# Own queries behind the last group's first matrices, and own rows made by three engines

## What was changed

Three parts. (1) The folding of the own rows was done by VectorE alone; now GpSimd does the small factors, ScalarE scales the second half of x, and VectorE does the last step, and all who need both wait for `own_made` of 2. (2) TensorE does the up matrices of group 3 first, then the transposes of the own rows (`own_turns`), then the gate matrices of group 3, then the products of the own queries; ScalarE takes u of group 3 out before the queries. (3) Eight transposes are added ahead of `t2(2)`, and the numbers ahead of the parts of the third down product go from 8, 12, 10, 6 to 0, 0, 6, 8.

```diff
--- before.py
+++ after.py
@@ -392,7 +392,7 @@
             sp.wait_ge(wo_done, G)
             home_free("q1")
             home_free("wo")
-            sp.wait_ge(own_made, 1)
+            sp.wait_ge(own_made, 2)
             piece(PARTED)
             sp.wait_ge(pt_done, U)
             home_free("scores")
@@ -488,6 +488,14 @@
             rate3(4, 2); rate2(6); rate2(7); rate4(4, 2); rate3(6, 2); rate4(6, 2)
 
 
+            pool.wait_ge(xn2_made, G)
+            for i in range(SHARERS):
+                nc.gpsimd.tensor_scalar(rates_of_half[i], rates_of_half[i], own[:, i:i + 1], None, ALU.mult)
+                ins = nc.gpsimd.tensor_scalar(shifts_of_half[i], shifts_of_half[i], own[:, i:i + 1], None, ALU.mult)
+            link(ins)
+            nc.gpsimd.tensor_tensor(r_own, *rates_of_half, ALU.add)
+            nc.gpsimd.tensor_tensor(shift_own, *shifts_of_half, ALU.add).then_inc(own_made, 1)
+
             pool.wait_ge(z_done, U)
             pool.wait_ge(base_in, 16)
             nc.gpsimd.tensor_tensor(dbo_r, dbo_r, slot_r, ALU.add).then_inc(base_made, 1)
@@ -585,6 +593,10 @@
                 act.wait_ge(ln4_rate, g + 1)
                 nc.scalar.activation(o[g], x[:, g], ACT.Identity, bias=r4[:, 1, g:g + 1],
                                      scale=r4[:, 0, g:g + 1]).then_inc(xn2_made, 1)
+
+            def own_upper():
+                act.wait_ge(xn2_made, G)
+                nc.scalar.activation(rows_of_half[1], rows_of_half[1], ACT.Copy, scale=own[:, 1:2]).then_inc(xn2_made, 1)
 
             def x2_out(u):
                 act.wait_ge(t2_done, u + 1)
@@ -665,7 +677,7 @@
             ln2_squares(5); ln4_squares(2); ln4_squares(3); slot_exp(0); xn2_out(2); xn2_out(3); pt_out(0)
             ln3_squares(4); ln3_squares(5); x2_out(1); ln2_squares(6); ln2_squares(7); ln4_squares(4)
             ln4_squares(5); ln3_squares(6); ln3_squares(7); xn2_out(4); xn2_out(5); slot_exp(1); x2_out(2)
-            ln4_squares(6); ln4_squares(7); pt_out(1); xn2_out(6); xn2_out(7); slot_exp(2); x2_out(3); pt_out(2)
+            ln4_squares(6); ln4_squares(7); pt_out(1); xn2_out(6); xn2_out(7); own_upper(); slot_exp(2); x2_out(3); pt_out(2)
             slot_exp(3); pt_out(3)
 
 
@@ -676,7 +688,7 @@
             def up_out(g):
                 act.wait_ge(piece_used, used(g, 0))
 
-                act.wait_ge(own_made, 1)
+                act.wait_ge(own_made, 2)
 
                 wait(act, ut_done, g)
                 nc.scalar.copy(u_half[0], bank[0])
@@ -704,12 +716,14 @@
                     ins = nc.scalar.activation(x1o[:, j], x1o[:, j], ACT.Identity, bias=shift_own[:, j:j + 1])
                 ins.then_inc(residual_made, 1)
 
-            def own_queries():
+            def own_parts():
                 act.wait_ge(cq_in, 16)
                 nc.scalar.copy(cq[:, 0], cq_raw).then_inc(cq_split, 1)
                 for k in range(KC):
                     act.wait_ge(xo_t_done, k + 1)
                     nc.scalar.copy(x2o[:, 0, k], bank[6 + k]).then_inc(xo_hi_made, 1)
+
+            def own_queries_out():
                 for m in range(HM):
                     act.wait_ge(qh_done, m + 1)
                     nc.scalar.activation(qh[:, m], bank[6 + m], ACT.Identity, bias=cbq_c[:, m:m + 1]).then_inc(qh_made, 1)
@@ -723,9 +737,9 @@
             down_out(1)
             silu_exp(2)
             own_rows()
-            own_queries()
-
+            own_parts()
             up_out(3)
+            own_queries_out()
             silu_exp(3)
             down_out(2)
             down_out(3)
@@ -973,13 +987,7 @@
 
             def own_rows():
 
-                dve.wait_ge(xn2_made, G)
-                for i in range(SHARERS):
-                    nc.vector.tensor_scalar(rates_of_half[i], rates_of_half[i], own[:, i:i + 1], None, ALU.mult)
-                    nc.vector.tensor_scalar(shifts_of_half[i], shifts_of_half[i], own[:, i:i + 1], None, ALU.mult)
-                link(nc.vector.tensor_scalar(rows_of_half[1], rows_of_half[1], own[:, 1:2], None, ALU.mult))
-                nc.vector.tensor_tensor(r_own, *rates_of_half, ALU.add)
-                nc.vector.tensor_tensor(shift_own, *shifts_of_half, ALU.add)
+                dve.wait_ge(xn2_made, G + 1)
                 nc.vector.scalar_tensor_tensor(out=x1o_words, in0=rows_of_half[0], scalar=own[:, 0:1], in1=rows_of_half[1],
                                                op0=ALU.mult, op1=ALU.add).then_inc(own_made, 1)
 
@@ -1351,7 +1359,7 @@
             out_project(1, 1); spread(2, 0); out_project(1, 2); out_project(1, 3); spread(2, 1); out_project(2, 0)
             spread(2, 2); out_project(2, 1); out_project(2, 2); spread(2, 3); t2(0); out_project(2, 3)
             slot_scores(0); out_project(3, 0); out_project(3, 1); slot_transposes(0); out_project(3, 2); t2(1)
-            out_project(3, 3); slot_scores(1); slot_products(0); t2(2); slot_transposes(1); slot_scores(2)
+            out_project(3, 3); slot_scores(1); slot_products(0); keep_clock(8); t2(2); slot_transposes(1); slot_scores(2)
             slot_products(1); t2(3); slot_transposes(2); slot_scores(3); slot_products(2); slot_transposes(3)
             fade_products(); slot_products_turned()
 
@@ -1389,12 +1397,12 @@
                 pe.wait_ge(piece_in[SLOT_OF[n]], 16 * SLOT_OF[:n + 1].count(SLOT_OF[n]))
                 return slot[SLOT_OF[n]]
 
-            def up_and_gate(g):
+            def up_and_gate(g, sides=(0, 1)):
 
                 wait(pe, y_out, g - 1)
                 wait(pe, slots_made, g)
-                for w, free in ((0, u_out), (1, g_out)):
-                    wait(pe, free, g)
+                for w in sides:
+                    wait(pe, (u_out, g_out)[w], g)
                     for part in range(KC):
                         for n in range(2):
                             mats = weights(g, w, 2 * part + n)
@@ -1448,7 +1456,7 @@
                 wait(pe, slots_made, g + 1)
                 for n in range(4):
                     if g == GROUPS - 2:
-                        keep_clock((8, 12, 10, 6)[n], to=2)
+                        keep_clock((0, 0, 6, 8)[n], to=2)
                     down_part(g, n)
 
             def down_last():
@@ -1466,7 +1474,7 @@
                 pe.wait_ge(slots_made, GROUPS)
                 down_turn(GROUPS - 1)
 
-            def own_queries():
+            def own_turns():
 
                 pe.wait_ge(xo_made, 1)
 
@@ -1475,6 +1483,9 @@
                     for j in range(OJ):
                         ins = nc.tensor.transpose(bank[6 + k][:, j * P:(j + 1) * P], xn2o[:, j, k * P:(k + 1) * P], ident)
                     ins.then_inc(xo_t_done, 1)
+
+            def own_queries():
+
                 pe.wait_ge(xo_lo_made, KC)
                 pe.wait_ge(cq_split, 2)
                 for m in range(HM):
@@ -1492,8 +1503,10 @@
             down(1)
             down_turn(1)
             turn(2)
+            up_and_gate(3, (0,))
+            own_turns()
+            up_and_gate(3, (1,))
             own_queries()
-            up_and_gate(3)
 
             pe.wait_ge(qh_made, HM)
             turn(3)
```

## The computation

```python
x = x + layernorm(attn(layernorm(x)))        # x: 4 x 1024 x 256, a recurrent attention, 8 heads
xn2 = layernorm(x)
o = slot_query + mha(slot_query, xn2, xn2)   # 16 slots
h = layernorm(o) * g + b
y = (silu(h @ W1[e]) * silu(h @ Wg[e])) @ W2[e]      # expert e for slot e: 256 -> 1024 -> 256
o = o + y
q = xn2 @ c_Wq + c_bq                        # the "own queries": 512 rows of each core
x = x + layernorm(mha(q, o, o))              # each row reads the 16 slots
```

## Baseline

| what | number |
|---|---|
| median of 3 runs | 212.31 us (208.28 to 225.84) |
| the profiled execution | 208.34 us, span 206.6 us on the slowest core (201.8 to 206.6) |
| PE, DVE, ACT, POOL busy | 88%, 46%, 39%, 24% |
| chain that ended last | PE 63%, DMA 13%, DVE 10%, ACT 4% |
| DMA | 57.00 MB, mean 276 GB/s |
| PE busy in 150 to 155 us | 0.00 us, granted clock 0.50 |
| DMA share in 150 to 155 us | 0.98 |

### Profiler output for the unedited kernel

How to read it: one execution, slowest core, us unless ns; L and a number is a source line. 1 busy time by engine, 2 the same in 40 slices (tenths; PEclk the granted TensorE clock), 3 DMA queues, 4 the chain that set the end, 5 groups by cost and what they waited for, 6 DMA issues and landing times.

```text
span 206.6 us, 3471 instructions; the slowest of 8 cores (201.8 to 206.6 us)
## 1 busy us (share of the span) xinstructions
PE 181.0 (88%) x1287; PEld 120.7 (58%) x1287; DVE 95.3 (46%) x266; ACT 79.8 (39%) x189; POOL 50.0 (24%) x80
## 2 busy tenths in 40 slices
PE   6879999999999999697899999999408999999990
PEld 4667777777766777475762423525306246567970
DVE  5479935893488996459130322311311023001753
ACT  2289557455575488952202020020731110000741
POOL 1309750488147565410110000000000000000134
PEclk9999999999999999889999999999755899999699
DMA  5999999999996998973998999999999999950003
GB/s 117 284 321 342 335 352 341 335 352 324 322 314 235 301 317 267 286 286 84 255 300 297 317 327 320 343 362 324 339 356 335 346 352 338 292 214 3 0 0 103
DMA packets 11271, 57.00 MB, mean 276 GB/s; under 512 B 1212, under 2 KB 3006, under 8 KB 5366
## 3 DMA queue, kind: packets, MB, share of 16 engines
q1 hardware_dynamic: 11254, 56.78, 83.6%
HBM read 56.25 MB, written 0.52 MB: 275 GB/s over the span
## 4 chain that ended last, share of the span: by engine, by line
PE 63%; DMA 13%; DVE 10%; ACT 4%; SPq 4%; issue 3%; POOL 1%; ACTq 0%; DVEq 0%; POOLq 0%
PE bank L1160 15%; PE bank L1404 13%; DMA cq_raw<-in_c_wq 8%; DMA st.dwkt<-in_d_wkt 5%; PE bank L1432 5%; PE bank L1249 5%; PE bank L1332 5%; PE bank L1272 3%; PE bank L1417 2%; PE bank L1230 2%; ACT scores.p L602 1%; PE bank L1526 1%; PE bank L1205 1%; SPq L340 1%; SPq L337 1%
## 5 line engine op out<-in xcount | busy, mean ns | idle before, releaser
L1404 PE MATMUL bank<-slots,small 128*1 128x512 f32 x248 | 27.5, 592 | 0.0
L500 POOL TENSOR_TENSOR vb<-small,cst 128x128 f32<-128x128 f32 x2 | 0.8, 408 | 84.3 <-ACT small L750 84.3
L1404 PEld LDWEIGHTS bank<-slots,small 128*1 128x1 f32 x248 | 6.0, 83 | 18.8 <-issue 18.5
L1249 PE MATMUL bank<-wo,q 128*128 128x256 f32 x64 | 16.5, 388 | 0.2 <-DVE q L865 0.2
L1039 DVE COPY spare<-bank 128x512 f32<-128x512 f32 x4 | 2.8, 692 | 29.7 <-PE bank L1404 29.7
L1432 PE MATMUL bank<-slots,small 128*1 128x256 f32 x256 | 15.4, 379 | 0.0
L1332 PE MATMUL bank<-cst 128*128 128x128 f32 x112 | 15.1, 277 | 0.0
L427 POOL TENSOR_TENSOR small<-small 128x2 f32<-128x2 f32 (+1 forms) x17 | 12.0, 705 | 12.0 <-DVE small L798 7.3
L1160 PE MATMUL bank<-xt,wq 128*128 128x512 f32 (+1 forms) x60 | 12.7, 349 | 1.9 <-DVE wq L816 1.9
L459 POOL TENSOR_TENSOR q<-q,st 128x256 f32<-128x256 f32 (+1 forms) x12 | 11.5, 955 | 11.7 <-DVE st L858 11.6
L1332 PEld LDWEIGHTS bank<-cst 128*128 128x128 f32 x112 | 12.4, 143 | 3.1 <-issue 3.1
(11 more groups left out here) (233 smaller groups left out, 348.4 us busy)
## 6 DMA issues: line engine op xcount, KB each, us to landing
slots<-in_experts SPq DMA_DIRECT2D x46, 1024.0 KB, 18.9
x<-in_x SPq DMA_DIRECT2D x4, 256.0 KB, 8.1
slots<-in_experts SPq DMA_DIRECT2D x2, 512.0 KB, 30.8
wq.raw<-in_wqkv SPq DMA_DIRECT2D x1, 512.0 KB, 7.9
wk.raw<-in_wqkv SPq DMA_DIRECT2D x1, 512.0 KB, 8.5
wv.raw<-in_wqkv SPq DMA_DIRECT2D x1, 512.0 KB, 10.7
wo<-in_wo SPq DMA_DIRECT2D x1, 512.0 KB, 11.0
x<-in_experts SPq DMA_DIRECT2D x1, 512.0 KB, 4.0
```

The source lines that it names most:

```text
L1249: ins = nc.tensor.matmul(bank[OUT_BANK[g]][:, 0:D], q[b][:, c, j * P:(j + 1) * P], wo[:, c], start=False, stop=c == CH - 1)
L1404: ins = nc.tensor.matmul(bank[2 * w + n][32 * j:32 * j + 1], hcur[:, part, g * GROUP + j:g * GROUP + j + 1], mats[j], start=part == 0, sto ...
```

## Forecast, written ahead of the run

The expert matrix stream and TensorE, behind it in the last third, were taken to hold the end. 2.0 + 0.9 = 2.9 us off 208.3 us, less 0.2 us for the end steps, gave 205.6 us; range 202.8 to 208.4 us.

## On the chip

New time over old: 0.9897, so faster.

| | before | after |
|---|---|---|
| median of all runs | 209.0 us (207.43 to 225.84, 12 runs) | 207.44 us (204.89 to 218.49, 12 runs) |
| ratio to before | 1 | 0.9897, 95% interval 0.9864 to 0.9929 |
| spans of the eight cores | 201.8 to 206.6 us, mean 204.1 | 200.8 to 206.2 us, mean 203.1 |

The ratio leaves disturbed runs out and the medians do not; the profiled execution of the kernel after, 208.03 us, is one of its longer ones, so the two traces are compared core by core. The kernel is 1.0% faster. Core 4, whose rows stand ahead of the prediction, went from 206.6 to 203.7 us in the two traces.

The account below looks back on a forecast made before the run.

Parts of the forecast that it names:

- TensorE is about 2 us behind the stream, and that gives 2 us: Last down part: weights landed about 2 us before TensorE started it at 186.66 us; starting as they land gives 2.0 us.
- TensorE is then some 6 us ahead: Third down product: 3.5 us of up matrices moved into the cq_raw wait and 22 fillers cut put TensorE ahead of the stream.
- The stream ends 0.9 us earlier, because the parted piece is issued earlier: Weight stream, dry in 94 to 96 us: own rows' last step 1.4 us sooner, counted as 0.9 us.
- the pieces behind it, which were to gain 0.6 us: Weight loads after the parted piece: they wait for later products, which were to gain about 0.6 us.
- Eight transposes: I count nothing: Idle stretch of TensorE: eight more transposes may save part of a slow-clock stretch; counted as nothing.
- 0.2 us for the steps at the end at a lower clock: Steps at the end: they start from a TensorE that waited more, at a lower clock in places; 0.2 us taken off the gain.
- the forecast's way to a slower kernel: Last down parts and read stage: waits with fewer fillers halve TensorE's clock, costing about 4 us: 209.5 us; over 2% slower 0.05.

## Afterwards

### Why the prediction was right in its size, and where it was not

**The main cause.** Before the change TensorE set the end: it reached the read stage, the part behind the last down product, 3.6 us after the last weights had come, on the mean of the cores. After it, 1.8 us: TensorE had less to do behind the wait for cq_raw and now waits for expert matrices instead. Their stream, 48 of the 57 MB, which no part of the change shortened, now sets the end on most cores. The proof is 1 MB less to load: the old kernel gained nothing from it (ratio 0.997, interval 0.9937 to 1.0003), and its read stage started where it had, 79.1 us after the first product with an expert matrix (the first up product); the new kernel went from 0.9897 to 0.978 (0.9706 to 0.9854), and its read stage from 77.4 to 75.1 us. The forecast was 205.6 us from 208.3, that is 2.7 us or 1.3%; measured were 1.0%, about 2.1 us.

**"TensorE is about 2 us behind the stream, and that gives 2 us."** Right on the mean: 1.8 us in the gap from the last weights to the read stage, 1.6 us in the start of the read stage (79.0 to 77.4 us after the first up product). The size is partly luck. It was read on core 4, where the stream had ended at 183.5 us, 3.2 us and not 2 ahead of the last down part at 186.66, and where the change brought the read stage 3.9 us forward (80.4 to 76.5); on core 6 it brought nothing (80.0 and 80.2). That from 155.84 us on TensorE had no idle time was right but for 0.39 us at 169.7.

**"TensorE is then some 6 us ahead."** Wrong in size. I counted 3.5 us of up matrices in the wait plus 22 fillers. But the gate matrices of the last group now came too late: TensorE waited for them twice (3.36 and 0.94 us on core 4), on the mean the own queries started 51.8 us after the first up product in place of 46.2, and the order brought the transposes of the last group forward by only 1.1 us (58.15 to 57.03 us). With the 22 fillers, at 0.12 us each, that makes 3.8 us; 1.8 us of it was spent waiting for pieces in the last eight parts. On most cores the miss cost nothing, as anything over 2 us ahead is lost anyway. That also shows in the halves: moving the queries alone closed the gap to 1.8 us, and so did cutting the 22 fillers alone (ratio 0.9929).

**"The stream ends 0.9 us earlier, because the parted piece is issued earlier."** This is the step that failed: 0. Times here count from the start of ScalarE's normalisation of row blocks 4 and 5, the anchor. The own rows' last step did start earlier, 7.5 us after it in place of 8.9 to 10.6 (six small instructions and not five stood ahead of it), and the parted piece was issued at 9.0 in place of 11.0 us on the mean. But the pieces behind it, which were to gain 0.6 us, were issued 0.1, 0.5 and 0.5 us later (14.1, 17.3 and 21.7 us), and the first piece of the ring at 26.2 in place of 25.7. These parts alone gave a ratio of 1.0026 (0.9974 to 1.0077). The stream's end stayed, 75.6 us after the first up product against 75.4, and 34 us after the anchor 34.3 MB had come in either kernel. The idle time moved. Two windows of core 2 before the change, then the same windows after it:

```profile
94.00:96.00 2.00, 1.29 (x6) 0.79 (x5) 1.90 (x9) 0.60 (x4) 0.00 (x0) 1.00 0.10 10
...
110.00:112.00 2.00, 2.00 (x24) 0.48 (x20) 0.00 (x0) 0.50 (x2) 0.00 (x0) 1.00 0.64 197
```

```profile
94.00:96.00 2.00, 2.00 (x11) 1.77 (x10) 1.09 (x4) 0.01 (x1) 0.00 (x0) 1.00 0.91 270
...
110.00:112.00 2.00, 2.00 (x24) 0.52 (x20) 0.00 (x0) 0.00 (x0) 0.00 (x0) 1.00 0.05 8
```

The early piece filled 94 to 96 us, and then the stream ran dry at 110 us, as every slot was loaded and the ring waited for the first up product. In half-microsecond windows under 60 GB/s, the stretch from 3 to 16 us after the anchor had 3.4 us before and 3.0 after, the one from 16 to 34 us had 0.4 before and 2.1 after; 8.0 MB came in both stretches together before, 7.8 MB after.

**"Eight transposes: I count nothing."** They did what they could: on the four cores where the clock had fallen to 0.50 to 0.66 in 86 to 88 us, eight slot score products took 3.1 to 3.6 us before; after, they took 2.0 us on every core. ScalarE gave it back: its new 1.15 us scaling stands ahead of the slots' exponentials, which started 7.5 us after the anchor on all cores, as they had where the clock had fallen, and not 6.3. The first up product came 25.1 us after the anchor on all cores, 1.2 us later than on the four cores where the clock had held (23.9) and 0.3 us earlier than on the others. With the scaling taken off ScalarE it was 23.9 us, on the six cores of that trace whose clock held.

The Trainium skill, in "ScalarE: Activation LUTs", section "Step-by-step: what each stage is for", has one element per lane in 0.833 ns whatever the function. By that, 1024 elements are an estimated 0.85 us; the trace has 1.15 us for the whole instruction, so the two agree if about 0.3 us of it is fixed.

**"0.2 us for the steps at the end at a lower clock."** On the mean it was 0: 17.9 us from the start of the read stage to the end of the span, before and after. On core 4 it was 2.5 us (17.4 to 19.9), with the granted clock at 0.54 in 184 to 189 us. Core 6, the slowest, paid ahead of the read stage: it waited 2.03 us for a matrix, its clock was 0.57 in 176 to 184 us, and two groups of fillers and a down part took 2.8 us longer than at the full clock, so that it reached the read stage 4.2 us after its last weights and TensorE still set its end. That was the forecast's way to a slower kernel, there put at 4 us; it came true on two cores of this trace, and not in the ratio. It may be why the trace shows only 1.1 us between the anchor and the read stage (103.7 to 102.5) where the ratio says about 2.1; no run shows that.

**What stays open** is whether the end of the stream would come earlier with the own rows early and ScalarE's scaling elsewhere. With the rows back on VectorE and the rest of the change kept, the first up product was 1.2 us earlier and the stream ended at the same time after the anchor as in the kernel after, at a rate of 331 GB/s against 334.

### What to carry to other kernels

Where an engine trails a stream by 2 us, any edit that frees 2 us of it brings them, and a second one adds little (here the two measured 0.9929 for one and 0.9897 for both) and leaves waits behind which the clock can fall: read how long after the last byte the engine starts its last part, and stop there. To make a saturated stream end earlier, follow the idle time and not the wait that was removed; a load issued earlier only helps until the next wait of the same queue. And when a step goes from a busy engine to a "free" one, look at what that engine does next on the path of the other chain: the 1.15 us on ScalarE moved the first up product from 23.9 to 25.1 us after the anchor, 1.2 of the 1.5 us that the kept clock was worth on four cores, and a plain loss on the other four.

### What the runs showed of the hardware

- The stream moved 335 to 341 GB/s per core before the change and 331 to 337 after it in the steady part of the trace (113 to 175 us), with all eight cores loading, at a DMA share of 0.99 to 1.00. The Trainium skill, "DMA: Bandwidth & Descriptors", section "Specifications", puts the HBM limit at about 358 GB/s for a core; the trace agrees over these 62 us, 5 to 8% below it; a single window of 2 us shows more, 385 GB/s at 110 to 112 us on core 4.
- Behind a long wait for weights TensorE's clock was half for the work that followed. Core 2 of the kernel after, four windows; the number ahead of the DMA share is the granted clock, 1.00 being 2.4 GHz and 0.50 1.2 GHz:

```profile
145.00:150.00 5.00, 5.00 (x45) 1.72 (x48) 1.59 (x8) 3.82 (x9) 0.00 (x0) 1.00 0.98 352
150.00:155.00 5.00, 1.73 (x16) 0.11 (x8) 0.55 (x1) 1.20 (x3) 0.00 (x0) 1.00 1.03 341
155.00:160.00 5.00, 1.89 (x8) 0.10 (x8) 1.34 (x3) 1.37 (x3) 0.00 (x0) 0.56 0.97 328
160.00:165.00 5.00, 4.97 (x15) 2.59 (x16) 1.29 (x2) 0.18 (x1) 0.00 (x0) 0.50 1.00 354
```

TensorE was busy 1.73 and 1.89 us of 5, and eight gate products then took 1.89 us where eight took 1.04 us at 149.65 us. Not every wait did it: after the 1.23 us wait at 174.81 us on core 4, 14 fillers took 1.75 us, the full-clock time, and the next 14 after the 2.03 us wait on core 6 took 2.82 us.
